# Four mask multiplies of the first two attentions on GpSimd instead of VectorE, in a four-layer graph network

## What was changed

Tiles 3 and 6 of batches 0 and 1 are masked by a GpSimd `tensor_tensor` on the same buffers, placed between the roots of GpSimd's program. VectorE skips these four, and ScalarE's `p_hi` waits on a semaphore of its own for them.

```diff
+POOL_MASKS = ((0, 3), (0, 6), (1, 3), (1, 6))
...
             row_root(0)
             norm_root(0, 0)
+            def mask(i, t):
+                pool.wait_ge(S["ex"], i * C + t + 1)
+                pool.wait_ge(S["adj_up"], t + 1)
+                nc.gpsimd.tensor_tensor(att[:, t % RING], att[:, t % RING], adjT[:, t, :], ALU.mult).then_inc(S["pm_p"], 1)
+
             row_root(1)
+            mask(0, 3)
             norm_root(0, 1)
+            mask(0, 6)
             pool.wait_ge(S["deg_ok"], C)
             inverse_root(dis[:], deg[:]).then_inc(S["dis_ok"], 1)
             norm_root(1, 0)
+            mask(1, 3)
+            mask(1, 6)
...
             def p_hi_part(i, t):
                 t8, s = i * C, t % RING
-                act.wait_ge(S["pm"], t8 + t + 1)
+                if (i, t) in POOL_MASKS:
+                    act.wait_ge(S["pm_p"], POOL_MASKS.index((i, t)) + 1)
+                else:
+                    act.wait_ge(S["pm"], t8 + t + 1 - len([m for m in POOL_MASKS if m < (i, t)]))
...
             def mask(i, t):
+                if (i, t) in POOL_MASKS:
+                    return
                 t8, s = i * C, t % RING
                 dve.wait_ge(S["ex"], t8 + t + 1)
                 tt(att[:, s], att[:, s], adjT[:, t, :], ALU.mult).then_inc(S["pm"], 1)
```

## The computation

```python
# x (8, 1024, 128), adj (1024, 1024)
x = _layernorm(x + _L0_gnn_ref(x, adj, L0_gnn_weight, L0_gnn_bias))
# layer 1
Q = x @ q
K = x @ k
A = jnp.einsum('bnd,bmd->bnm', Q, K) / jnp.sqrt(jnp.float32(128))
A = jnp.exp(jnp.tanh(A / 8.0) * 8.0) * adj
A = A / jnp.sum(A, axis=-1, keepdims=True)
x = _layernorm(x + A @ x @ v)
x = _layernorm(x + _L2_gnn_ref(x, adj, ...))
x = _layernorm(x + _L3_gnn_ref(x, adj, ...))
```

## Baseline

| | |
|---|---|
| median of 3 runs | 675.4 us (673.63 to 675.59) |
| profiled execution | 675.26 us, span 673.2 us |
| PE busy | 630.7 us (94%) |
| DVE busy | 588.1 us (87%) |
| ACT busy | 417.9 us (62%) |
| POOL busy | 73.5 us (11%) |
| mask (L891, DVE) | 64 times, 1218 ns mean |
| p_lo (L896, DVE) | 64 times, 1217 ns mean |

### Its profile

How to read it: one execution, slowest core, us unless ns; L and a number is a source line. 1 busy time by engine, 2 the same in 40 slices (tenths; PEclk the granted TensorE clock), 3 DMA queues, 4 the chain that set the end, 5 groups by cost and what they waited for, 6 DMA issues and landing times.

```text
span 673.2 us, 17817 instructions
## 1 busy us (share of the span) xinstructions
PE 630.7 (94%) x7574; PEld 482.4 (72%) x7574; DVE 588.1 (87%) x1529; ACT 417.9 (62%) x723; POOL 73.5 (11%) x50
## 2 busy tenths in 40 slices
PE   8896779989999999999999999999999999799894
PEld 4454545779667986789667986789767986449794
DVE  7989899789899899889899899889898889899435
ACT  6969797254883659365883659465883659424402
POOL 0101210011001200021001200021001200111002
PEclk9999989989999999999999999999999999989998
DMA  8610000001000100002000100002000100000102
GB/s 339 242 64 1 1 1 1 1 2 33 2 1 1 45 22 2 1 2 64 1 2 1 39 28 1 2 1 65 1 2 2 33 2 1 1 1 2 33 2 64
DMA packets 12447, 18.76 MB, mean 28 GB/s; under 512 B 592, under 2 KB 9040, under 8 KB 12368
## 3 DMA queue, kind: packets, MB, share of 16 engines
q1 hardware_dynamic: 12368, 17.63, 7.8%
HBM read 13.44 MB, written 4.19 MB: 26 GB/s over the span
## 4 chain that ended last, share of the span: by engine, by line
PE 65%; DVE 25%; ACT 5%; issue 2%; POOL 1%; ACTq 0%; DVEq 0%
PE r L1304 13%; PE r L1306 13%; PE r L1305 13%; DVE p_lo L896 4%; DVE att L891 4%; PE r L1352 4%; PE av L1462 3%; DVE stats L580 3%; PE av L1465 2%; PE av L1464 2%; ACT att L399 2%; PE m L1304 2%; PE m L1306 2%; PE m L1305 2%; PE r L1310 2%
## 5 line engine op out<-in xcount | busy, mean ns | idle before, releaser
L246 POOL TENSOR_TENSOR small<-small,minus_half 128x8 f32<-128x8 f32 (+1 forms) x40 | 69.1, 1732 | 587.8 <-DVE small L607 295.7
L891 DVE TENSOR_TENSOR att<-att,adjT 128x1024 f32<-128x1024 f32 x64 | 77.9, 1218 | 7.2 <-ACT att L401 7.1
L399 ACT ACTIVATE att<-r,coef 128x1024 f32<-128x1024 f32 x64 | 70.4, 1100 | 16.3 <-PE r L1306 15.8
L896 DVE SCALAR_TENSOR_TENSOR p_lo<-p_hi,att 128x1024 f16<-128x1024 f16 x64 | 77.8, 1217 | 0.0
L1304 PE MATMUL r<-xq,a_hi 128*128 128x128 f16 x448 | 76.0, 219 | 0.0
L1306 PE MATMUL r<-xq,a_lo 128*128 128x128 f16 x448 | 76.0, 219 | 0.0
L1305 PE MATMUL r<-xq,a_hi 128*128 128x128 f16 x448 | 76.0, 219 | 0.0
L1304 PE MATMUL r<-rs,a_hi 128*128 128x128 f16 x448 | 75.8, 219 | 0.0
L1306 PE MATMUL r<-rs,a_lo 128*128 128x128 f16 x448 | 75.8, 219 | 0.0
L1305 PE MATMUL r<-rs,a_hi 128*128 128x128 f16 x448 | 75.8, 219 | 0.0
L289 ACT ACTIVATE p_hi<-att 128x1024 f16<-128x1024 f32 x64 | 66.8, 1044 | 5.8 <-DVE att L891 5.7
(11 more groups left out here) (402 smaller groups left out, 2124.3 us busy)
## 6 DMA issues: line engine op xcount, KB each, us to landing
adjT<-in_adj_t SPq DMA_DIRECT2D x8, 512.0 KB, 7.9
x<-in_x SPq DMA_DIRECT2D x7, 512.0 KB, 5.0
out<-outb SPq DMA_DIRECT2D x7, 512.0 KB, 3.5
pq<-in_adj SPq DMA_DIRECT2D x2, 512.0 KB, 8.5
u<-in_adj SPq DMA_DIRECT2D x2, 512.0 KB, 9.2
tmp<-in_adj SPq DMA_DIRECT2D x2, 512.0 KB, 9.7
x2s<-in_adj SPq DMA_DIRECT2D x2, 512.0 KB, 9.4
outb<-in_x SPq DMA_DIRECT2D x1, 512.0 KB, 11.2
```

The source lines that it names most:

```text
L246: return nc.gpsimd.tensor_tensor(dst, src, minus_half[:, 0:src.shape[-1]], ALU.pow)
L399: nc.scalar.activation(att[:, s], dst[:], ACT.Tanh, scale=c_tanh).then_inc(S["th"], 1)
L891: tt(att[:, s], att[:, s], adjT[:, t, :], ALU.mult).then_inc(S["pm"], 1)
L896: stt(p_lo[:, s], p_hi[:, s], -LO_UP, att[:, s], ALU.mult, ALU.add).then_inc(S["pl"], 1)
```

## A guess before measuring

VectorE was taken to bound the kernel from about 50 to 116 us. Four moved masks cost about 5 us net in stalls, less 1.4 us falling into waits, giving plus 3.6 us: 679.0 us, range 672.8 to 683.5.

## Timing with the edit

The kernel now needs 0.89% more time.

The kernel became slower: 682.34 us median (679.19 to 683.07, 9 runs) against 675.59 us (673.56 to 677.37, 9 runs), ratio 1.0089 with a 95% interval of 1.0066 to 1.0112, that is 6.0 us more (4.5 to 7.6 us); the two medians themselves lie 6.75 us apart. Of the nine executions three took 679.2 to 679.7 us and six 681.6 to 683.1 us. The profiled one, one of the three, took 679.22 us and spans 677.3 us.

The account below looks back on a forecast made before the run.

Parts of the forecast that it names:

- slower, by VectorE being held: At the moved masks, a long GpSimd multiply holds up VectorE's next two-input instruction; plus 3.6 us, chance of slower 0.67.
- the multiply's length: GpSimd's mask multiply, timed by no row: between one and three times VectorE's 1.22 us, likeliest twice, 2.4 us.
- what the removal is worth by itself: Masks off VectorE, engines independent: 0.2 us at (0, 3), 0.5 at (0, 6), 0.1 at (1, 3), 1.1 at (1, 6); 1.9 us less.
- the terms of the sum: Each moved mask returns 1.13 us and costs 2.4 us of stall; about 5 us for four, less 1.4 us for waits.
- which instructions are hit: VectorE instructions the four GpSimd masks would meet and hold up: p_lo, the residual, the LN shift and p_lo again.

## Afterwards

### Why the prediction was right, and where its steps missed

**The main cause.** While GpSimd multiplied a 128x1024 tile (2.35 us), one VectorE instruction each time was held until the multiply was done. Four were held so: p_lo (the low fp16 part of a tile, 1.22 us grown to 2.82), two LayerNorm shifts of 8 elements (0.16 and 0.17 us grown to 2.21 and 2.31 us) and a 128x128 weight scaling (0.28 to 2.39 us). That is 7.9 us in a stretch in which VectorE sets the pace. The four masks taken off VectorE returned less: the stretch from the first mask to VectorE's read of the layer-2 sums behind the second attention grew from 71.47 to 76.79 us, by 5.32 us. Two runs show it from both sides. With all masks kept on VectorE and four 128x1024 multiplies (1.89 us alone) added on GpSimd at the same places, for which no other engine waited, the same four instructions were held for 6.6 us, the stretch grew by 7.09 us and the kernel took 683.94 us against 676.81 us. With the multiplies replaced by a 12-element power of 2.26 us, for which ScalarE waited just as long, it shrank by 2.04 us and the kernel took 673.78 us against 675.42 us. So the hold comes with GpSimd's long access to the tile, and neither with its being busy nor with the later arrival of the four tiles.

**Right: slower, by VectorE being held.** The prediction read this from one pair of rows of the kernel before: GpSimd's inverse square root of 8 elements took 1.64 us beside small VectorE instructions, but 2.55 us when started 0.16 us into a mask of VectorE. If GpSimd waits out a long VectorE instruction, a long GpSimd instruction can do the same to VectorE. The Trainium skill, SBUF — State Buffer, section "Summary: rules for kernel authors", says that beside VectorE with two SBUF inputs and a reading GpSimd, the later one blocks until the first finishes. The shift grown from 0.17 to 2.31 us agrees. With the power in place of the multiply the trace differs from it: p_lo, with two SBUF inputs, started 0.63 us into a 2.26 us power that reads SBUF and took its usual 1.23 us. Here the measurement decides: a GpSimd instruction that reads little did not hold VectorE.

**Right: the multiply's length.** No row timed it; the prediction bounded it by one and three times VectorE's 1.22 us and took 2.4 us. It was 2.35 us. The Trainium skill, GPSIMD Engine Reference, section "Engine selection", calls two-input elementwise work on GpSimd about twice as slow as on VectorE; the trace agrees with 2.35 / 1.22 = 1.93.

**Right: what the removal is worth by itself.** The prediction had 0.2, 0.5, 0.1 and 1.1 us for the four masks, 1.9 us in all, since after a removed mask the next condition soon binds. With the masks left out altogether, the stretch shrank by 0.19, 0.62, 0.10 and 1.14 us, 2.05 us, and the kernel took 674.96 us against 676.81 us.

**Missed: the terms of the sum.** Having said that the removal was worth 1.9 us, the prediction then credited each moved mask with its full 1.13 us (4.5 us), charged 2.4 us for each stall (9.6 us) and took 1.4 us off for stalls that fall into waits: plus 3.6 us. The runs show 2.05 us for the removal, 7.9 us for the stalls and about 0.5 us of them in a wait, together the 5.32 us of the stretch. The stalls were shorter than charged because each held instruction started 0.06 to 0.62 us into the multiply and was held only for the rest of it (at the fourth 1.02 us, of which the multiply itself waited 0.97). By place the stretch grew by 1.40, 1.00, 1.95 and 0.97 us, at three places just the stall less what the removal is worth there; only at the second, tile 6 of batch 0, did 0.5 us of the stall fall into a wait. So the forecast came near because its errors partly cancel: 2.5 us too much credit, 1.7 us too much stall and 0.9 us too much taken off for waits. The worst place, tile 3 of batch 1, shows how a held 8-element instruction travels: ScalarE's normalization waits for the shift, its exponential follows in program order, and VectorE idles 0.87 us for it before its next mask, as it does with the masks left out, so that the removed 1.13 us is lost and the stall of 2.05 us stays nearly whole.

**Missed: which instructions are hit.** The prediction named p_lo, the residual, the shift and p_lo again. Hit were p_lo, the shift twice and the weight scaling. The second and third multiplies stand right behind the root whose result the shift waits for, so they start just before it (72.54 against 72.60 us, 98.66 against 98.83 us); GpSimd's program order in the change showed this.

**Missed in the experiments: reads alone.** In a run with a write-only fill of 2.45 us in place of each multiply I expected nobody to be held. The fill left the two-input instructions alone (p_lo 1.23 us, shift 0.17 us) but held tensor_scalar instructions (five of the LayerNorm 3.06 instead of 1.37 us), the stretch grew by 2.62 us, and the kernel took 678.12 us against 676.81 us. The Trainium skill, SBUF — State Buffer, section "Who interferes with whom", says that tensor_scalar can enter a 2-port mode that contends with GpSimd of any kind, and a two-input instruction only with a GpSimd instruction that reads; this run's 3.06 and 1.23 us agree with both halves.

**What stays open: the rest of the whole time.** The kernel became 6.0 us slower by the ratio (interval 4.5 to 7.6) and 6.75 us by the medians, the stretch by 5.32 us, the profiled span by only 4.1 us; the profiled execution of the changed kernel, 679.22 us, is one of its three shortest, and the six others took 681.6 to 683.1 us. In the profiled pair 1.5 us came back behind the attentions, between the third-layer root of batch 0 and the next: 132.99 to 146.87 us before, 138.34 to 150.69 us after. TensorE's granted clock differs there. Windows of TensorE before:

```profile
132.00:138.00 6.00, 3.54 (x36) 0.89 0.00 1
138.00:144.00 6.00, 6.00 (x59) 0.82 0.01 3
```

and after:

```profile
132.00:138.00 6.00, 6.00 (x58) 1.00 0.00 0
138.00:144.00 6.00, 3.53 (x37) 1.00 0.00 1
```

Before, part of this time ran at the lower of the two clock levels (1.2 instead of 2.4 GHz), after a gap of TensorE; after, none did. The four other traces divide the same way: with the multiplies added the same two roots lie 12.35 us apart and the clock is 1.00 in each of three 6 us windows from 132 to 150 us; with the masks left out, the fills or the powers they lie 14.01 to 14.03 us apart and the lowest window is at 0.72 to 0.83. Where the executions without a trace had such dips isn't known, so how the difference of medians divides between the stalls and the clock isn't settled beyond the 5.32 us of the stretch. From the second of these roots to 596 us of the span the offset of the two traces stays at 3.8 us within 0.02 us: TensorE, busy nearly all of this time, passes the delay on and gives none back.

### What to carry to other kernels

An idle GpSimd isn't free help for a busy VectorE: before moving work, list which VectorE instructions will start meanwhile, and charge what is left of a GpSimd instruction on a large tile to the first of them that can be held, however small it is: here those with two tensor inputs in SBUF and a 128x128 tensor_scalar. A GpSimd instruction on a few elements, such as the 12-element power, cost VectorE nothing. Here 4.5 us of masks were moved, worth only 2.05 us by themselves, and cost 7.9 us of stalls. A long GpSimd instruction placed right behind a short one whose result VectorE awaits is the worst place, for the awaited result and the stall meet on the critical path.

### What the hardware showed that I had not expected

- An 8-element VectorE instruction was held as long as a 1024-element one: 0.17 us became 2.31 us.
- A write-only fill of GpSimd (2816 fp32 elements per partition, 2.45 us) left p_lo at 1.23 us but held tensor_scalar instructions by 1.2 to 1.7 us.
- The multiply with the same adjacency tile as both inputs, into scratch, was shorter than with two different tiles, 1.89 against 2.35 us, and the VectorE shifts beside it grew only to 1.85 and 1.75 us, against 2.31 and 2.21 us.
- A GpSimd power of 12 elements that took 2.26 us held nothing on VectorE. It was held itself: started 0.12 us into a p_lo, it took 3.23 us.
- In all five later traces the offset to the trace of the kernel before is constant to 0.1 us from about 150 to 596 us. Then it jumps within 20 us in four of them: by 2.6 us with the masks left out and with the fills, by 1.4 us with the small power and by 1.3 us with the added multiplies; the changed kernel's doesn't. All six traces have a dip of the granted clock there (of the windows 590 to 610 and 610 to 630 us the lower mean is 0.86 to 0.91), so its timing is the likely cause, which was not tested. A single time of this kernel can hide an effect under 3 us, while the offset at a fixed instruction shows it.
